# The remainder of twelve weight chunks: subtracted on VectorE, or built in a PSUM bank by TensorE

**Profile.** One profiled execution on the slowest core, in us unless ns is written; L12 is line 12 of the kernel. 1 busy time (PEld: TensorE's weight loads), 2 busy tenths in 40 slices (PEclk: granted clock), 3 DMA queues, 4 the chain that ended last, 5 costly groups with the idle time before them and its releaser, 6 DMA issues.

```text
span 976.4 us, 16131 instructions
## 1 busy us (share of the span) xinstructions
PE 912.1 (93%) x5416; PEld 795.8 (82%) x5416; DVE 689.8 (71%) x1402; ACT 528.8 (54%) x1044; POOL 84.3 (9%) x170
## 2 busy tenths in 40 slices
PE   4678689899999999999999999999999999999997
PEld 3447679788897888878897889878898888888887
DVE  6766987786668775687658765687668775776453
ACT  4643477447634764447634664448645664455232
POOL 2110001200020001200021001200011001100000
PEclk9787879999999999999999999999999999999999
DMA  4011100010001000010001000010001000000000
GB/s 132 31 57 48 32 17 22 15 41 1 23 1 66 0 0 21 22 43 0 21 0 65 0 0 21 21 45 0 21 0 65 1 1 12 35 21 1 1 34 11
DMA packets 18813, 23.28 MB, mean 24 GB/s; under 512 B 1728, under 2 KB 15296, under 8 KB 18752
## 3 DMA queue, kind: packets, MB, share of 16 engines
q1 hardware_dynamic: 18176, 22.56, 7.1%
q10 hardware_dynamic: 576, 0.03, 0.0%
HBM read 14.19 MB, written 4.19 MB: 19 GB/s over the span
## 4 chain that ended last, share of the span: by engine, by line
issue 54%; PE 29%; DVE 8%; POOL 4%; ACT 2%; DMA 1%; POOLq 0%; DVEq 0%; SPq 0%; ACTq 0%
PE mixer L561 2%; PE up_bank L481 2%; PE down L481 2%; PE down L482 2%; PE down L483 2%; PE up_bank L483 2%; PE up_bank L482 2%; PE gate_bank L481 2%; PE gate_bank L483 2%; PE gate_bank L482 2%; DVE xbc L897 2%; PE mixer L481 2%; PE mixer L482 1%; PE mixer L483 1%; POOL rms L1131 1%
## 5 line engine op out<-in xcount | busy, mean ns | idle before, releaser
L481 PE MATMUL down<-wd_hi,in_hi 128*128 128x256 f32 x512 | 145.2, 284 | 0.7 <-DVE in_lo L1018 0.7
L482 PE MATMUL down<-wd_lo,in_hi 128*128 128x256 f32 x512 | 144.6, 282 | 0.0
L483 PE MATMUL down<-wd_hi,in_lo 128*128 128x256 f32 x512 | 144.3, 282 | 0.0
L897 DVE SCALAR_TENSOR_TENSOR xbc<-mixer,chan,xbc 128x510 f32<-128x510 f32 (+1 forms) x162 | 111.1, 686 | 28.3 <-ACT xbc L689 23.4
L767 ACT ACTIVATE act_sb<-gate_bank 128x512 f32<-128x512 f32 (+1 forms) x144 | 78.8, 547 | 82.7 <-PE gate_bank L483 81.5
L753 ACT ACTIVATE in_hi<-act_sb 128x512 fp32r<-128x512 f32 (+1 forms) x144 | 83.4, 579 | 68.9 <-PE down L483 55.6
L481 PE MATMUL up_bank<-hT_hi,wu_hi 128*128 128x512 f32 (+1 forms) x288 | 109.1, 379 | 11.1 <-DVE act_sb L1032 11.0
L481 PE MATMUL gate_bank<-hT_hi,wg_hi 128*128 128x512 f32 (+1 forms) x288 | 115.2, 400 | 4.5 <-DVE wg_lo L1085 4.5
L1032 DVE SCALAR_TENSOR_TENSOR act_sb<-up_bank,act_sb 128x512 f32<-128x512 f32 (+1 forms) x144 | 90.6, 629 | 37.6 <-PE up_bank L483 20.1
L483 PE MATMUL gate_bank<-hT_hi,wg_lo 128*128 128x512 f32 (+1 forms) x288 | 108.2, 376 | 0.0
L482 PE MATMUL gate_bank<-hT_lo,wg_hi 128*128 128x512 f32 (+1 forms) x288 | 107.6, 374 | 0.0
(11 more groups left out here) (205 smaller groups left out, 2008.5 us busy)
## 6 DMA issues: line engine op xcount, KB each, us to landing
xbc<-in_u_t_dram SPq DMA_DIRECT2D x7, 512.0 KB, 3.6
h_sb<-in_u_dram SPq DMA_DIRECT2D x7, 512.0 KB, 4.0
h_res<-h_sb SPq DMA_DIRECT2D x7, 512.0 KB, 3.4
out_dram<-h_res SPq DMA_DIRECT2D x7, 512.0 KB, 3.3
scales<-in_ffn_s_dram SPq DMA_DIRECT2D x24, 128.0 KB, 2.0
packed<-in_ffn_w_dram SPq DMA_DIRECT2D x8, 96.0 KB, 1.9
xbc<-in_u_t_dram SPq DMA_DIRECT2D x2, 256.0 KB, 2.7
xbc<-in_W_in_dram SPq DMA_DIRECT2D x1, 512.0 KB, 5.8
```

The costliest lines, as they stand in the source:

```text
L481: nc.tensor.matmul(dst, lh, rh, start=first, stop=False, skip_group_check=True)
L482: nc.tensor.matmul(dst, lh, rl, start=False, stop=False, skip_group_check=True)
L483: return nc.tensor.matmul(dst, ll, rh, start=False, stop=last, skip_group_check=True)
L897: ins = stt(acc[:, :, d:], src[:, :, 0:SEQ - d], chan[:, c:c + 1], acc[:, :, d:], ALU.mult, ALU.add)
```

**Timings so far.**

| | before |
|---|---|
| time, median of 3 | 977.73 us |
| time of the profiled execution | 978.1 us |
| its span | 976.4 us |
| TensorE matmuls busy (PE) | 912.1 us (93%) |
| VectorE busy (DVE) | 689.8 us (71%) |
| ScalarE busy (ACT) | 528.8 us (54%) |
| GpSimd busy (POOL) | 84.3 us (9%) |

**Task.**

```python
def dequant_nvfp4(W_packed, scales, block=32):
    idx = jnp.stack([W_packed & 15, W_packed >> 4 & 15], axis=-1).reshape(N, -1)
    vals = NVFP4_LUT[idx].reshape(N, K // block, block) * scales[:, :, None]
    return vals.reshape(N, K)
...
x = _layernorm(x + mixer(x))            # x: 16 x 256 tokens, 256 wide
Wg, Wu, Wd = map(dequant_nvfp4, ...)    # 2048x256, 2048x256, 256x2048
gate, up = xt @ Wg.T, xt @ Wu.T
x = _layernorm(x + (gelu(gate) * up) @ Wd.T)
```

**Modification.** For chunks 12 to 23 the remainder is no longer `fp32 - high` on VectorE straight into the low part (`rest` is gone). TensorE copies the fp32 chunk into a PSUM bank with a product by the identity, subtracts the high part with a product by minus the identity, and ScalarE copies the bank into the low part, as for chunks 0 to 11. All twelve use one bank, the second of the down product, so each take-off waits for the low part of the chunk ahead. A value that reuses a buffer now waits for the take-off (`wt_rest`) of the chunk two ahead.

```diff
-TAKE_OFF = {"x5": [0], "x0": [1], "z0": [2], "x2": [3], "x3": [4], "D0": [5], "Y0": [6], "XT1": [7],
-            "gT0": [8], "op0": [9], "gT1": [10], "op1": [11]}
+TAKE_OFF = {FIRST: {"x5": [0], "x0": [1], "z0": [2], "x2": [3], "x3": [4], "D0": [5], "Y0": [6], "XT1": [7],
+                    "gT0": [8], "op0": [9], "gT1": [10], "op1": [11]},
+            0: {"x0": [12], 1: [13], "z1": [14], "x2": [15], 3: [16], "z3": [17], "CB0": [18], 5: [19], 6: [20],
+                "XT1": [21], "D1": [22], "Y1": [23]}}
...
-            return (GB, UB, *OB)[c % 4]
+            return (GB, UB, *OB)[c % 4] if c < BESIDE_FIRST else OB[1]
...
@@ tensor
-                for c in TAKE_OFF.get(item, ()) if kind_of(g) == "first" else ():
+                for c in TAKE_OFF[g].get(item, ()):
                     b = chunk_bank(c)
                     pe.wait_ge(valued.sem, c + 1)
                     if c >= 4:
 
-                        pe.wait_ge(wt_lo.sem, c - 3)
+                        pe.wait_ge(wt_lo.sem, c - 3 if c < BESIDE_FIRST else c)
                     nc.tensor.matmul(b[:, :], ident[:, :], chunk_out(c), start=True, stop=False, skip_group_check=True)
                     pe.wait_ge(wt_hi.sem, c + 1)
                     nc.tensor.matmul(b[:, :], minus_i, prep_dst(c)[0], start=False, stop=True,
@@ scalar
-                for c in LOWER[g].get(item, ()) if kind_of(g) == "first" else ():
+                for c in LOWER[g].get(item, ()):
                     lower(c)
@@ vector
-                    dve.wait_ge((wt_rest if c - 2 < BESIDE_FIRST else wt_lo).sem, c - 1)
+                    dve.wait_ge(wt_rest.sem, c - 1)
...
-            def rest(c):
-                dve.wait_ge(wt_hi.sem, c + 1)
-
-                dve.wait_ge(wt_lo.sem, c)
-                upper, lower = prep_dst(c)
-                tt(lower, chunk_out(c), f32(upper), ALU.subtract).then_inc(wt_lo.sem, 1)
-
             def prep(g, item):
-                for c in LOWER[g].get(item, ()) if kind_of(g) != "first" else ():
-                    rest(c)
```

**Forecast.** VectorE was taken to bound the stretch up to 118 us, then waits alternating between engines, with TensorE full around 142 to 148 us. Sum: 977.7 - 3.4 + 3 + 2.5, near 980 us; 975 to 986 eight times in ten.

**Effect.** Run time went up by 0.59%.

The kernel with the change takes 984.61 us (median of 5 runs, 981.26 to 985.05) against 977.73 us: ratio 1.0059, 95% interval 1.004 to 1.0078. Measured again, unchanged, in ten runs, it takes 981.47 us against 977.6 us: 1.0037, 1.0017 to 1.0057. It is slower, by 4 to 7 us.

The account below looks back on a forecast made before the run.

Parts of the forecast that it names:

- VectorE's relief: On VectorE, twelve subtractions of 0.685 us go, 8.2 us in all; five stand ahead of dA_lo, 3.4 us of chain.
- VectorE sets the pace up to 118 us: From about 88 to 118 us VectorE is the full engine; losing five subtractions there shortens the chain by 3.4 us.
- Such bubbles: Up to CB0, VectorE waits for x1 and x3 behind held take-offs, giving back about 3 us, all the gain there.
- 1.1 to 1.4 us a chunk on TensorE: TensorE's added products for each moved chunk cost 1.1 to 1.4 us, about 15 us in all.
- Behind CB0: After CB0, six chunks cost TensorE about 7.5 us, against 3 us idle and perhaps 2 us relief: about 2.5 us longer.
- The other side: Take-offs fill gaps, TensorE keeps full clock through the stretch, VectorE's relief stays: 975 us; faster by over 0.2% got 0.25.

**Why the prediction was right in its direction and short in its size.**

The forecast was 980 us, slower, from three terms: VectorE's relief, bubbles that give it back, and TensorE's added products behind CB0. The kernel took 984.61 us, and 981.47 us in a second set of ten runs beside 977.6 us of the kernel before.

- The main cause of the loss: take-offs, the products that build a chunk's remainder in the bank, stand in TensorE's in-order queue ahead of the products of x1, x2 and x3, whose results VectorE needs, and wait there for a PSUM bank that ScalarE empties late. With the change, TensorE stood for 4.91 us before the take-off of chunk 13, VectorE for 4.33, 1.18 and 2.02 us before its convolution steps (taps) on x1, x2 and x3, and VectorE's way from x5, the block ahead of x0, to the norm of group 0 grew from 87.98 us (87.28 in a second trace) to 95.39 us (95.47). With ten of the twelve take-offs put one to four items later it was 87.07 us, and the kernel took 974.97 us beside 977.32 us of the kernel before; with only ScalarE's copy put ahead of its next rounding it was 88.75 us and the kernel took 976.05 us. TensorE holds its products back rather than going round the wait: the first product of x1 began at 98.06 us, behind the take-off that began at 95.79 us. The Trainium skill, PSUM — Partial Sum Buffer, section Engine vs sequencer instructions, states that matmuls start and complete in program order and that ScalarE's queue is strictly first in, first out. The trace agrees with this rule.
- "VectorE sets the pace up to 118 us, and loses 3.4 us there": the pace was read rightly, since before the change VectorE showed no wait between x5 and dA_lo, but the relief never showed in the time. Instructions overlap a little (a subtraction of 0.68 us at 114.44 us is followed by the next instruction at 115.05 us), so twelve subtractions of 0.685 us were worth 7.0 us of busy time and not 8.2. Even with ten take-offs later, the way to dA_lo was 30.61 against 30.78 us, for VectorE then waited three times, 2.77 us in all.
- "Such bubbles", idle stretches of VectorE, "give back about 3 us": this is the step that failed, by its size. The mechanism was named, with both of its waits, but the way from x5 to dA_lo grew by 6.36 us where 0.4 less was expected; with the relief of 3.4 us that is 9.8 us of bubbles, three times the term. VectorE's idle time in that stretch says nearly the same: 4.33, 1.18 and 2.02 us ahead of taps and twice 0.79 us ahead of in_lo, 9.1 us. What was missed is that one late value is followed by a rounding, a copy, a take-off and an x product one after the other, and that TensorE, having idled for 4.91 us, did the last two at the half clock (granted 0.53 from 94 to 100 us): from the first product of the take-off to x1 2.27 us, against 1.09 us at full clock for chunk 12.
- "1.1 to 1.4 us a chunk on TensorE, about 15 us in all": right at full clock (1.09 us), 2.27 us at the half clock for chunks 13 and 21. The Trainium skill, FP8 and Floating Point Precision, section TensorE Precision Notes, counts four passes through the array for true fp32. An estimate from it, four passes for the product by the identity and one for that by minus the identity at the 0.23 us from one 512-column product to the next, is 1.15 us, 0.06 us above the trace. With those products cut to 32 columns and all waits kept, the stretch was 3.15 us shorter than with the change and 4.26 us longer than before it, so this work is the smaller part.
- "Behind CB0", the first item that needs dA_lo, "about 2.5 us longer": 1.05 us from dA_lo to the norm of group 0, or 1.84 us by the second traces of both kernels (56.50 and 58.34 us).
- Not seen at all: behind group 0 the kernel became 2.36 us shorter, which hid part of the loss. That is about the length of four pauses of VectorE that only the kernel before has (last section); why they went is open.
- So the time came near the forecast partly by luck. By the marks of the two first traces the spans differ by 6.36 + 1.05 - 0.65 - 2.36 = 4.40 us (the third term is that x5 began earlier): the bubbles were three times the term, and a smaller cost behind dA_lo and a gain that nobody had counted made up for part of it.
- The other side, that take-offs fill the gaps, the clock stays full and the kernel takes 975 us, came true for the clock in part only: the granted clock was 1.00 from 106 to 118 us and 0.99 from 142 to 148 us, where it had been 0.88 from 112 to 118 us and 0.56 from 142 to 148 us, but 0.53 from 94 to 100 us, where it had been 0.72. The time went the other way, since the bubbles came to more than the relief. What the fuller clock gave back later on, no run separates; the same work stands some 6 us later in the changed kernel, so equal windows hold different work.

**What to carry to other kernels.**

Work moved off a full engine onto one with gaps fits only if its inputs are ready when the queue gets there: put it behind everything that others wait for, not at the first item where it is allowed. Where one buffer is shared, put the step that frees it ahead of the step that waits for new data on the same engine. Compare marks inside the stretch of the change as well as whole times: here the stretch of each kernel came out within 0.7 us in two traces, and its loss as 7.4 and 8.2 us, while the whole times said 7 and 4 us in two sets of runs.

**What the runs showed of the hardware that was not expected.**

- In both traces of the kernel before, VectorE pauses in each of groups 2 to 5 ahead of the third tap of x5 for 0.37 to 0.74 us, with no other engine to wait for (2.6 and 2.4 us in four waits from 290 to 840 us), and a group takes 110.3 to 110.4 us. In all six traces with the new code it does not, and groups 2 to 5 take 109.6 to 110.0 us, though that part of the kernel is the same. In the first traces the four groups take 441.41 us before and 438.66 after, 2.75 us less. Why was not tried; it is about 0.65 us a group that no diff shows.
- Group 1 takes 110.1 to 111.2 us in five traces and 114.5 to 114.7 us in three (the second of the change, that with copies first and that with chunks 13 and 14 later), with the same work in it. Windows of 4 us of the kernel with the change in its second trace, then in its first:

```profile
190.00:194.00 4.00, 4.00 (x18) 3.71 (x17) 3.03 (x8) 0.60 (x1) 0.60 (x2) 0.50 0.00 0
194.00:198.00 4.00, 4.00 (x15) 3.58 (x15) 0.69 (x4) 2.15 (x3) 0.29 (x1) 0.50 0.00 0
```

```profile
190.00:194.00 4.00, 4.00 (x20) 3.71 (x19) 3.06 (x8) 0.75 (x2) 0.39 (x2) 0.59 0.00 0
194.00:198.00 4.00, 4.00 (x22) 3.40 (x22) 2.27 (x6) 3.14 (x4) 0.51 (x1) 1.00 0.00 0
```

Behind the lull at the end of group 0 (TensorE busy for 1.83 and 1.61 us of the 4 us from 186 us) TensorE is granted the half clock, and how soon it gets the full one back differs from run to run: 0.50 against 1.00 from 194 to 198 us. The 3.4 us between 111.07 and 114.46 us are about the distance between the two clusters of times, and as large as most effects studied here. That this is what parts the clusters is likely, not shown, as no trace splits the other executions.
- The kernel before has two clusters too: of 31 executions 19 took 975.05 to 977.97 us and 12 took 980.17 to 981.25 us. Of the 13 beside the second measurement of the change eight lie in the lower cluster (median 976.55 us) and five in the upper one (981.15 us); with the change the medians are 981.14 and 984.70 us. Cluster against cluster the change costs 4.6 and 3.6 us. In the first measurement four of the five times with the change were over 983 us and one of the five of the kernel before over 980 us, which is how 7 us came out.
